# Fp32 sums of the second attention layer: the whole tiles paired in two 64-column tiles of the array

## The diff under test

Nothing is done at an even whole tile any more. At the odd one both are summed, each with 64 columns of weights instead of 128: the even tile into partitions 0 to 63 of the PSUM pair, the odd one into partitions 64 to 127. The two halves are added later in any case, by the output projection, whose weights stand in both halves. The number of matmuls stays (four for two tiles), and so do the lists of orders; the semaphore that counts summed tiles rises by 2 at the odd one.

```diff
                 if t == 0:
                     pe.wait_ge(s_acc[q % 2], gi(2, CREDIT + q // 2))
+                if not is_split(n) and t % 2 == 0:
+                    return
                 if not is_split(n):
                     pe.wait_ge(s_gw, gi(NQ, q + 1))
                     for c in range(2):
-                        ins = mm(a[:, c * N:(c + 1) * N], gwh[q % 2][:, t, :],
-                                 f[:, q, t, c * N:(c + 1) * N], start=(t == 0), stop=False)
-                    ins.then_inc(s_pvf, 1)
+                        for u in range(2):
+                            rows = slice(u * CI, (u + 1) * CI)
+                            ins = mm(a[rows, c * N:(c + 1) * N], gwh[q % 2][:, t - 1 + u, 0:CI],
+                                     f[:, q, t - 1 + u, c * N:(c + 1) * N], start=(t == 1), stop=False)
+                    ins.then_inc(s_pvf, 2)
                 else:
```

## The computation

```python
theta = einsum('oc,bcn->bon', theta_w, xf) + theta_b[:, None]     # 64 x 4096
phi   = einsum('oc,bcn->bon', phi_w, xf) + phi_b[:, None]
g     = einsum('oc,bcn->bon', g_w, xf) + g_b[:, None]
attention = softmax(einsum('bci,bcj->bij', theta, phi), axis=-1)  # 4096 x 4096
out = einsum('bci,bij->bcj', g, attention)                        # the sum over i
out = einsum('oc,bcn->bon', W_w, out) + W_b[:, None]
return x + out
```

## The kernel as it stood

| | |
|---|---|
| median of 3 runs | 3189.78 us (3185.34 to 3190.25) |
| the profiled execution | 3190.14 us, span 3188.2 us |
| TensorE matmul busy, whole span | 2957.9 us (93%) |
| VectorE, ScalarE, GpSimd busy | 73%, 67%, 72% |
| in 500 to 780 us, the loop of layer 1 for the first image | TensorE 271.63 of 280 us, ScalarE 199.15, GpSimd 194.60, VectorE 191.88 |
| granted TensorE clock there | 1.00 |

### Its profile

The page is one execution under the profiler, slowest core; times in us unless marked ns, Lnnn a source line. Parts: engine busy times, 40 slices in busy tenths (PEclk is TensorE's granted clock), DMA queues, the critical chain, the costliest instruction groups (busy, mean ns, idle before and its releaser), DMA issues.

```text
span 3188.2 us, 40022 instructions
## 1 busy us (share of the span) xinstructions
PE 2957.9 (93%) x11316; PEld 2066.3 (65%) x11316; DVE 2326.3 (73%) x2654; ACT 2149.6 (67%) x3269; POOL 2308.2 (72%) x1617
## 2 busy tenths in 40 slices
PE   6999998999899998999989999899988999989998
PEld 4777765665677776566567777566656777756664
DVE  5888876667688886666678888666667888866664
ACT  3777776776477776777557777677755777767774
POOL 1888886667388888666638988766663888876666
PEclk9999999999999999999999999999999999999999
DMA  4677750001477774000057777400015677730000
GB/s 112 159 165 171 165 131 17 13 13 37 119 167 167 169 169 112 14 13 13 33 138 166 171 164 171 94 13 13 13 53 138 159 167 170 165 85 13 13 14 32
DMA packets 313892, 311.83 MB, mean 98 GB/s; under 512 B 36706, under 2 KB 299490, under 8 KB 313826
## 3 DMA queue, kind: packets, MB, share of 16 engines
q1 hardware_dynamic: 312576, 310.78, 40.7%
q10 hardware_dynamic: 1250, 0.23, 0.0%
HBM read 25.66 MB, written 8.39 MB: 11 GB/s over the span
## 4 chain that ended last, share of the span: by engine, by line
PE 37%; POOL 28%; issue 15%; DVE 7%; SPq 6%; ACT 4%; DMA 2%; POOLq 0%; ACTq 0%; DVEq 0%
POOL operands_r L1452 20%; PE score_slot L683 11%; PE bank_pair L760 10%; SPq L534 6%; PE bank_pair L769 6%; POOL operands_r L1526 3%; ACT work L881 2%; PE score_slot L598 2%; DVE st L1134 2%; POOL work L1469 2%; DVE work L1128 2%; PE bank_pair L621 1%; PE score_slot L798 1%; POOL x_stage L1472 1%; POOL x_residual L1477 1%
## 5 line engine op out<-in xcount | busy, mean ns | idle before, releaser
L598 PE MATMUL score_slot<-operands_r 128*128 128x512 f32 x3072 | 796.7, 400 | 53.4 <-ACT work L870 44.2
L1452 POOL TENSOR_TENSOR operands_r<-acc,operands_r 128x1024 fp32r<-128x1024 f32 x256 | 608.6, 2396 | 295.2 <-ACT operands_r L893 294.6
L881 ACT ACTIVATE work<-score_slot,st 128x1024 f32<-128x1024 f32 x496 | 552.7, 1114 | 385.9 <-DVE st L1134 325.6
L1134 DVE TENSOR_REDUCE st<-score_slot 128x1 f32<-128x1024 f32 x496 | 590.2, 1221 | 302.5 <-PE score_slot L683 299.5
L1171 DVE TENSOR_REDUCE st<-score_slot 128x1 f32<-128x1024 f32 x496 | 596.5, 1210 | 212.9 <-PE score_slot L598 208.0
L1526 POOL TENSOR_TENSOR operands_r<-work,operands_r 128x1024 fp32r<-128x1024 f32 x256 | 602.7, 2377 | 202.0 <-ACT operands_r L965 202.0
L598 PEld LDWEIGHTS score_slot<-operands_r 128*128 128x128 f32 x3072 | 567.6, 190 | 233.9 <-ACT work L870 84.6
L870 ACT ACTIVATE work<-score_slot,st 128x1024 f32<-128x1024 f32 x512 | 567.6, 1109 | 203.0 <-DVE st L1171 145.2
L1452 POOL TENSOR_TENSOR operands_r<-work,operands_r 128x1024 fp32r<-128x1024 f32 x256 | 607.4, 2395 | 104.0 <-ACT operands_r L893 104.0
L1128 DVE STREAM_TRANSPOSE work<-work 128x1024 f32<-128x1024 f32 x512 | 619.8, 1228 | 15.4 <-ACT work L870 6.7
L683 PE MATMUL score_slot<-operands_r 128*128 128x512 f32 x1984 | 563.1, 419 | 35.8 <-ACT work L881 15.1
(11 more groups left out here) (158 smaller groups left out, 2655.3 us busy)
## 6 DMA issues: line engine op xcount, KB each, us to landing
acc<-work SPq DMA_DIRECT2D x1024, 128.0 KB, 2.3
work<-work SPq DMA_DIRECT2D x1024, 128.0 KB, 2.4
work<-in_x SPq DMA_DIRECT2D x16, 512.0 KB, 5.6
x_residual<-in_x SPq DMA_DIRECT2D x16, 512.0 KB, 4.8
x_stage<-in_x SPq DMA_DIRECT2D x32, 256.0 KB, 2.8
x_stage<-x_residual SPq DMA_DIRECT2D x32, 256.0 KB, 2.3
out<-x_residual SPq DMA_DIRECT2D x16, 512.0 KB, 2.8
wk_sb<-wk_t ACTq DMA_DIRECT2D x1, 64.0 KB
```

The lines of the kernel that those rows point to most:

```text
L598: ins = mm(s[:, c * N:(c + 1) * N], a[:, t * P:(t + 1) * P], kk[:, q * QW + c * N:q * QW + (c + 1) * N], start=first, stop=last)
L881: act.activation(f[:, q, t, :], home.bank[:, :], ACT.Exp, bias=nm1[:, q, t:t + 1], accum_out=z1[:, q, t:t + 1]).then_inc(home.s_free, 1)
L1134: dve.tensor_reduce(nm1[:, q, t:t + 1], home.bank[:, :], AXX, ALU.max, negate=True).then_inc(s_max1, 1)
L1452: pool.tensor_tensor(in_blocks(ptl[i]), swapped_pair(n), in_blocks(pth[i].bitcast(F32)), ALU.subtract).then_inc(s_lod, 1)
```

## Measured

Run time stayed within half a per cent, up by 0.48%.

| | before | after |
|---|---|---|
| median | 3185.34 us (5 runs, 3181.17 to 3190.25) | 3201.14 us (5 runs, 3199.89 to 3204.75) |
| TensorE busy, whole span | 93% | 2844.1 us, 89% |
| TensorE busy in 500 to 780 us | 271.63 of 280 us | 243.57 of 280 us |
| one group in the loop (image 1) | 39.5 us | 40.5 us |

The ratio is 1.0048, 95% interval 1.0034 to 1.0063: slower by half a per cent. The forecast was 3162 us, faster. It started from the 3189.78 us of three runs; five runs put the kernel before at 3185.34 us.

What follows compares the result with a forecast made beforehand. TensorE was taken to bound layer 1's loop; 0.8 us less per group over 28 groups in the loops gives 22 us, the four at an image's end about 6 us, hence 3162 us, range 3110 to 3290.

Steps and rivals of the forecast that it cites:

- five steps and 2.15 us: Pair of whole tiles: eight passes overlap as one, three twos, and one; 2.15 us instead of 3.45.
- worst case: Layer 1 loop: tiles do not stream at once, pair stays 3.45 us, kernel 3310 us; chance of slower 0.33.
- The chain: Quarter: two score tiles 2.2, pair 2.15, exponential 1.3, score tile 0.9, maximum 1.4, exponential 1.3; 9.2 us with handovers.
- the laying out: Chain spread over a group's four quarters, with T and G hiding part of it: 0.8 us less per group.
- 28 us less: Whole kernel: 22 us less from 28 groups in the loops, about 6 from the four at an image's end.
- 6 us: The four groups at an image's end, outside the loops: about 6 us less.

## Afterwards

### Why the prediction was wrong

**Main cause.** The kernel got slower because the exponentials of a quarter now wait behind a pair of sums that stands behind two score tiles, while the next score tiles wait for those exponentials. Before, the first whole tile of quarters 1 to 3 was summed ahead of the score tiles, and its exponential needed only its maximum. With the change kept and only this wait taken away (the pair then sums tiles of another quarter, so its result is not the reference's), the kernel took 3133.06 us instead of 3201.14. Summing both whole tiles in the later place with the old matmuls took 3396.64 us, 7.4 us more per group than before; the 64-column tiles gave 6.4 us of that back. What remains is 1.0 us per group of 39.5. Part of the 7.4 us comes from the signal and not from the place: both tiles are now reported at the end of the pair. In quarter 0, where the order did not change, this alone took the stretch between score tiles from 5.59 to 7.34 us with the old matmuls, and the 64-column tiles took just that back (5.60 us).

**Whether two 64-column tiles stream at once.** The prediction took it that they do, and put slower down only to the case that they do not. They do: eight fp32 passes in four steps instead of eight, 1.5 to 1.6 us off each pair where it bound (6.84 to 5.29 us from score tiles to score tiles in quarter 3). The prediction had counted five steps and 2.15 us, because both passes of a matmul go to the same tile; that was too much, and it erred against the change. So the forecast was wrong although its worst case did not come about.

**The chain.** The prediction said that a quarter becomes the chain score tiles, pair, exponential, score tile, maximum, exponential, and gave it 9.2 us. That mechanism is what the trace shows, at 9.5 us in quarter 1. The sizes inside were off both ways: the pair was shorter, but the second part, taken as 0.9 + 1.4 + 1.3 = 3.6 us, is 3.8 us, and in quarter 1 the first part is stretched because the second score tile waits for the low part of theta.

**The step that failed** is the one after it: "laid out over the four quarters, with those of T and G that hide part of it, I get 0.8 us less per group" (T and G are the small projections ahead of quarters 1 and 3). Its own chain of 9.2 us against 8.96 us said that quarters 1 and 2 gain nothing, and only the laying out, which no row stood behind, turned it into a gain. The quarters went from 11.1, 9.0, 9.0 and 10.5 us to 11.5, 9.5, 9.2 and 10.3 us: 1.0 us more per group and not 0.8 less. The small projection ahead of quarter 1 hid nothing. It takes a score slot, so the first score tile of the quarter then waits for the last exponential of the quarter before (that ends at 631.47 us, the score tile starts at 631.71) and not for the last but one. The same laying out gave 4 us more per group and 3310 us for the case that the tiles do not stream at once. The run with the old matmuls in the new place is that case, and it took 7.4 us more and 3396.64 us: the step was short there too. Over the 24 intervals between groups that show it, the error of 1.8 us is 44 us, and this is the whole miss: 28 us less were forecast, the profiled spans differ by 14.6 us more. The rest of the kernel got 10 us shorter, about what the forecast had for it (6 us, and 3 us for the first groups), though no run shows that it did so for the forecast's reason.

**Where the rest of the gain went.** The array was relieved of 6.8 us per group (16 steps of 0.43 us). Without the wait for the pair, a group took 38.0 us. With TensorE's order made even as well, so that each two score tiles are followed by the pair or by two split tiles, it took 3079.29 us, 36.2 us per group. The even order alone, with the wait, was worth nothing: 3202.3 us. So there are two limits, one behind the other. The wait for the pair makes the part with the pair 5.3 us long where the matmuls in it would need less; and where nothing but maximum and exponential lies between two score tiles and the next two, some 3.7 us pass, in which TensorE had one split tile of 0.92 us in two places of a group, with 0.83 us idle behind each. The prediction had both as parts of its chain, and then let the laying out over the quarters outweigh them. Even then only 3.3 us of the 6.8 came back. About 1.5 us went for entering and leaving the 64-column tiles (an estimate, four times the 0.37 us measured below), and TensorE still sat idle for 1.9 us of a group against 0.8 us before, in quarter 0 and at the start of quarter 1; the last 0.9 us were not taken apart. Putting the pair ahead of the score tiles in quarters 1 to 3 removes the first limit there and still sums the right tiles: 3166.33 us, 0.6% faster than before, and held there by the second.

**What stays open.** Why all that lies outside the 24 intervals became some 10 us shorter, by unequal amounts from image to image, was not taken apart. How the 7.4 us divide between the later place and the joint signal in quarters 1 to 3 is not shown. Nor was it tried to remove the wait without changing what is summed.

### What to carry to other kernels

Where an engine is 97% busy and its neighbours 70%, a shorter instruction is worth only the slack to the next round trip: add up the handovers from one use of a buffer to the next (here 3.7 to 3.8 us for two score tiles) and compare that with the work that the order leaves in each gap, gap by gap. Merging two operations also moves the earlier of them to the place of the later one; ask first who waits for the earlier one, and price the move with the old durations. If the two also report by one signal at the end, whoever waits for the first now waits for both; price that by itself, in a place where nothing moves. If a chain worked out says that nothing is gained, a finer count that says otherwise needs rows of its own.

### What the runs showed of the hardware

Two 64-column fp32 matmuls ran side by side at full rate, though each reads its own moving data from all 128 partitions: eight passes started within 1.4 us, and the four weight loads of 64 columns that came first ran within 0.20 us. A 64-column load took 0.136 us, one of 128 columns 0.189 us.

Going to the tiles and back took part of the gain. It is best read where TensorE never waits: with the pair ahead of the score tiles, from the split tile before the pair to the split tile after the score tiles, first with 64-column tiles, then with the old matmuls.

```profile
632.63 1.07 PE L773 MATMUL bank_pair<-operands_r 128*128 128x512 f32 x4
...
637.47 1.08 PE L773 MATMUL bank_pair<-operands_r 128*128 128x512 f32 x4
```
```profile
611.13 1.08 PE L772 MATMUL bank_pair<-operands_r 128*128 128x512 f32 x4
...
617.31 1.07 PE L772 MATMUL bank_pair<-operands_r 128*128 128x512 f32 x4
```

The stretch takes 4.84 us instead of 6.18, so 1.34 us are saved. Halving eight passes of 0.427 us would save 1.71 us, and 0.37 us per pair remain for going to the tiles and back. Some 0.1 us of it lies at the entry: after the last pass of the score tiles the first pass of the pair started 0.33 us later, and its weight load with it; with the whole array the first pass came 0.23 us later, and its load was 0.22 us ahead of it. Where TensorE waits behind the pair anyway (quarter 3 of the changed kernel) the way back is hidden, and 1.55 us of the 1.71 are saved. The Trainium skill, "TensorEngine Tiling (Array Packing)", Key Properties, says that a change of the tiling mode drains the engine. These rows agree with it and put a change there and back at 0.37 us here.

The granted clock in the loop (500 to 780 us) was 1.00 of the full 2.4 GHz before and after, though TensorE's busy share in that stretch fell from 97% to 87%.
